# A deformable-convolution, attention and MoE kernel: 16 copies of the sample positions in DRAM, and a token stage whose parts overlap

**Profiler page.** How to read it: one execution, slowest core, us unless ns; L and a number is a source line. 1 busy time by engine, 2 the same in 40 slices (tenths; PEclk the granted TensorE clock), 3 DMA queues, 4 the chain that set the end, 5 groups by cost and what they waited for, 6 DMA issues and landing times. The chain is left out here.

```text
span 1353.4 us, 26003 instructions; the slowest of 8 cores (1341.8 to 1353.4 us)
## 1 busy us (share of the span) xinstructions
PE 1206.9 (89%) x9169; PEld 990.8 (73%) x9169; DVE 1138.8 (84%) x4087; ACT 1040.8 (77%) x1087; POOL 705.2 (52%) x871
## 2 busy tenths in 40 slices
PE   5798889898999899999989999999859699995998
PEld 3788889888889898888989998899847333332344
DVE  7699998999989999999999999999846387876763
ACT  3799898898888888889889799999623577773554
POOL 2899987777777754554454455555334232320000
PEclk9999999999999999999999999999966699996998
DMA  1898999887988888899878799999510000001344
GB/s 39 195 226 215 232 239 229 217 225 215 229 221 224 218 220 226 208 228 229 236 214 217 194 242 222 226 235 236 127 32 1 1 1 1 1 1 63 131 135 139
DMA packets 67995, 226.31 MB, mean 167 GB/s; under 512 B 24193, under 2 KB 26331, under 8 KB 67859
## 3 DMA queue, kind: packets, MB, share of 16 engines
q1 hardware_dynamic: 67864, 224.64, 65.6%
HBM read 221.09 MB, written 3.53 MB: 166 GB/s over the span
## 5 line engine op out<-in xcount | busy, mean ns | idle before, releaser
L507 PE MATMUL t_ps<-tab,hx 112*124 112x116 f32 (+1 forms) x7200 | 843.5, 277 | 67.7 <-DVE acc L832 52.2
L507 PEld LDWEIGHTS t_ps<-tab,hx 112*124 112x124 f32 (+1 forms) x7200 | 813.0, 190 | 106.4 <-DVE acc L832 85.1
L832 DVE CUSTOM_DVE_ANT_0 t_ps<-t_ps,hy 124x261 f32<-124x261 f32 (+1 forms) x1600 | 637.3, 461 | 58.5 <-PE t_ps L507 57.9
L616 ACT ACTIVATE ab<-ab,hat_bias 112x1488 f32<-112x1488 f32 (+1 forms) x336 | 459.6, 1405 | 43.2 <-DMA ab<-px_dram 42.2
L873 POOL TENSOR_TENSOR dy<-iota_y,py 128x522 f32<-128x522 f32 x224 | 221.0, 987 | 300.8 <-DVE hx L789 300.7
L832 DVE DVE_READ_ACCUMULATOR2_ANT acc<- 124x1 f32 (+1 forms) x1600 | 225.1, 141 | 0.0
L897 POOL TENSOR_TENSOR hy<-dy,mask 128x522 f32<-128x522 f32 x224 | 213.5, 974 | 10.7 <-ACT dy L610 7.7
L789 DVE TENSOR_SCALAR hx<-ab 112x1488 f32<-112x1488 f32 (+1 forms) x224 | 209.1, 933 | 10.0 <-ACT ab L616 9.9
L624 ACT ACTIVATE hx<-ab 112x1488 f32<-112x1488 f32 (+1 forms) x112 | 147.0, 1312 | 15.2 <-PE t_ps L507 14.9
L1396 ACT ACTIVATE e<-s_ps 128x1024 f32<-128x1024 f32 x98 | 95.0, 1021 | 42.2 <-PE s_ps L1167 42.1
L606 ACT ACTIVATE dy<-dy 128x1044 f32<-128x1044 f32 (+1 forms) x112 | 108.6, 970 | 18.4 <-POOL dy L873 18.4
(11 more groups left out here) (162 smaller groups left out, 918.0 us busy)
## 6 DMA issues: line engine op xcount, KB each, us to landing
ab<-px_dram SPq DMA_DIRECT2D x192, 651.0 KB, 6.9
ab<-px_dram SPq DMA_DIRECT2D x144, 504.0 KB, 7.4
gates<-g_dram SPq DMA_DIRECT2D x28, 512.0 KB, 6.0
px_dram<-px_raw SPq DMA_DIRECT2D x4, 279.0 KB
x_in<-in_x_dram SPq DMA_DIRECT2D x6, 128.0 KB, 8.6
s_in<-samp_dram SPq DMA_DIRECT2D x6, 128.0 KB, 7.7
out_dram<-o_sb SPq DMA_DIRECT2D x6, 128.0 KB, 6.0
px_dram<-px_raw SPq DMA_DIRECT2D x3, 216.0 KB
```

What stands on the lines that cost most here:

```text
L507: i = nc.tensor.matmul(t_ps[0:m, n % 2, p, 0:YC], hx[:, g % 2, first:first + m], tab[:, g * YC:(g + 1) * YC], start=True, stop=True)
L616: nc.scalar.activation(v, v, ACT.Abs, bias=hat_bias[:, 0:1]).then_inc(s_ab, 1)
L832: i = V.tensor_tensor_reduce(out=tv, in0=tv, in1=hy[0:m, g % 2, l], scale=1.0, scalar=0.0, op0=ALU.mult, op1=ALU.add, accum_out=acc[0:m, g ...
```

**Old kernel.**

- time, median of 3: 1353.29 us
- the profiled execution's own time: 1355.15 us
- its span (slowest core, core 4): 1353.4 us
- spans of the 8 cores: 1341.8 to 1353.4 us
- mean granted TensorE clock of core 4: 0.958
- PE, weight loads: 1206.9 us (89%), 990.8 us (73%)
- DVE, ACT, POOL: 1138.8 us (84%), 1040.8 us (77%), 705.2 us (52%)
- DMA: 226.31 MB, mean 167 GB/s
- HBM read, written: 221.09 MB, 3.53 MB

**Computes.**

```python
# x: (8, 56, 56, 64)
def dcnv3(x, ...):
    xp = x @ inp_w.T + inp_b
    x1 = depthwise_conv3x3(x) + dw_b
    off = (x1 @ off_w.T + off_b).reshape(N, H, W, 16, 9, 2)
    m = softmax((x1 @ mask_w.T + mask_b).reshape(N, H, W, 16, 9))
    sampled = grid_sample_bilinear(groups_of(pad(xp)), positions(off))
    return (sampled * m).sum(points) @ out_w.T + out_b
y = x + dcnv3(layer_norm(x, ln1_g, ln1_b), ...)
h = gelu(layer_norm(y, ln2_g, ln2_b) @ fc1_w.T + fc1_b)
t = y + (h @ fc2_w.T + fc2_b)

# t: (8, 3136, 64), xn = layer_norm(t)
Q, K, V = xn @ Wq.T + bq, xn @ Wk.T + bk, xn @ Wv.T + bv
probs = softmax(einsum('bti,btj->btij', Q, K) / 8)
t = t + einsum('btij,btj->bti', probs, V)

# xf = layer_norm(t)
cw = top-2 of softmax(xf @ gate_w + gate_b), as weights over 8 experts
for e in range(8):
    acc += cw[:, e] * (gelu(xf @ W1[e] + b1[e]) @ W2[e] + b2[e])
t = t + acc
```

**Change tried.** The positions of blocks 1 to 6 are stored 16 times, four copies after each of the groups 9 to 12, and the broadcast to 112 partitions reads copy i for the partitions 7i to 7i+6. Block 0 keeps one copy. In the token stage the order of the pipeline's steps, and the places of the memsets, the bias of x, the first diagonals, the function table loads of ACT and tile 0's first expert work are changed; the last block's samples are stored and loaded by the token stage.

```diff
+COPIES = 16
-            def store_px(pb):
+            def store_px(pb, which):
                 sp.wait_ge(s_xf, pb + 1)
                 n = block_tokens(pb)
-                sp.dma_start(px_dram[pb, :, 0:HG * n]...).then_inc(s_xs, 16)
+                for copy in which:
+                    sp.dma_start(px_dram[pb, copy, :, 0:HG * n]...).then_inc(s_xs, 16)
 
             def spread(u, k):
...
                 if k == 0 and (g == 0 or u == 1):
-                    sp.wait_ge(s_xs, 16 * (pb + 1))
+                    sp.wait_ge(s_xs, 16 * (1 + COPIES * pb))
...
-                src = px_dram[pb, g // 8:g // 8 + 1, first * n:(first + 3) * n]
-                sp.dma_start(third(ab, u, k), src.to_broadcast([KH, 3 * n])).then_inc(s_sp[u % 2][k], 16)
+                src = px_dram[pb, :, g // 8, first * n:(first + 3) * n]
+                if pb == 0:
+                    src = src[0:1].to_broadcast([KH, 3 * n])
+                else:
+                    src = src.unsqueeze(1).to_broadcast([COPIES, KH // COPIES, 3 * n])
+                sp.dma_start(third(ab, u, k), src).then_inc(s_sp[u % 2][k], 16)
...
-                if g == 9 and t + 1 < NBLK:
-                    store_px(t + 1)
+                if 9 <= g < 13 and t + 1 < NBLK:
+                    store_px(t + 1, range((g - 9) * COPIES // 4, (g - 8) * COPIES // 4))
...
-                if g == 6 and t >= 2:
+                if g == 6 and t >= 1:
                     sp.wait_ge(s_store, 16 * (t + 1))
-                    load_samples(t - 1, t - 2)
-            sp.wait_ge(s_store, 16 * NBLK)
-            load_samples(NBLK - 1, NBLK - 2)
-            store_samples(NBLK - 1)
-            sp.wait_ge(s_store, 16 * (NBLK + 1))
-            load_samples(NBLK, NBLK - 1)
+                    load_samples(sp, samp_dram, tokens_in, t)
...
+                    if t == 4 and g % 2 == 0 and g // 2 < NTB:      # POOL, in the sampling stage
+                        if g == 0:
+                            pool.wait_ge(tokens_in.consts_loaded, 16 * len(tokens_in.weights))
+                            pool.wait_ge(s_init, 3)
+                        bias_x(g // 2)
...
         @block.sync                                                 # token stage
         def _(sp):
-            for dst, name in LATE:
+            store_samples(sp, samp_dram, tokens_in, NBLK - 1)
+            for dst, name in LATE[:4]:
+                sp.dma_start(flat(dst[:]), d[name]).then_inc(s_late, 16)
+            sp.wait_ge(tokens_in.samp_stored, 16 * (NBLK + 1))
+            load_samples(sp, samp_dram, tokens_in, NBLK)
+            for dst, name in LATE[4:]:
                 sp.dma_start(flat(dst[:]), d[name]).then_inc(s_late, 16)
...
             for t in range(NTB + 5):                                # TensorE
+                if 0 <= t - 1 < NTB:
+                    out_projection(t - 1)
+                if t < NTB:
+                    samp_transposes(t)
                 if 0 <= t - 2 < NTB:
                     h_transposes(t - 2)
-                if t < NTB:
-                    samp_transposes(t)
-                if 0 <= t - 1 < NTB:
-                    out_projection(t - 1)
+                if 0 <= t - 3 < NTB:
+                    fc2(t - 3)
+                if 0 <= t - 2 < NTB:
+                    fc1(t - 2)
                 if 0 <= t - 5 < NTB:
                     n_transposes(t - 5)
-                if 0 <= t - 2 < NTB:
-                    fc1(t - 2)
-                if 0 <= t - 3 < NTB:
-                    fc2(t - 3)
-                if t == NTB + 3:
+                if t == NTB + 1:
                     project(0)
...
+                if n == T_UNIT:                                     # unit 45 of 49
+                    c_transposes(0)
+                if n == L_UNIT:                                     # unit 46
+                    gate(0)
             sums(NU - 1)
             permute(NG - 2)
+            hidden(0, 0)
+            gate_transposes(0)
             permute(NG - 1)
-            for c in range(-1, NTB + 1):
+            for c in range(NTB + 1):
...
+            A(unread[:], half_power[:, 0:1], ACT.Gelu)              # ACT, ahead of the pipeline
...
+                if t == NTB + 1:
+                    A(unread[:], half_power[:, 0:1], ACT.Exp)
+                if t == NTB + 1:
+                    act.wait_ge(s_late, LATE_CONSTS)
+                    prepare(0)
...
+                if n == T_UNIT:
+                    c_copy(0)
+                if n == L_UNIT + 1:
+                    gate_exp(0)
+            A(unread[:], half_power[:, 0:1], ACT.Gelu)
+            gate_copies(0)
...
-            for t in range(1, NTB + 4):                             # DVE
+            for t in range(1, NTB + 5):
...
+                if t == 2:
+                    zeros_and_ones()
+                if t == NTB + 2:
+                    dve.wait_ge(s_late, LATE_CONSTS)
+                    prepare(0)
+                    first_diagonals()
...
+                if n == L_UNIT + 1:
+                    gate_first(0)
+                if n == L_UNIT + 2:
+                    gate_second(0)
...
+                if n == T_UNIT - 3:
+                    norm_first("c", 0)
+                if n == T_UNIT - 2:
+                    norm_second("c", 0)
...
-    px_dram = nc.dram_tensor("px_dram", (NBLK, 2, HG * TB), F32, kind="Internal").ap()
+    px_dram = nc.dram_tensor("px_dram", (NBLK, COPIES, 2, HG * TB), F32, kind="Internal").ap()
```

More of the change, by code:

```diff
@@ L159, in __init__ @@
         self.samp_stored = sem("samp_stored")
+        self.samp = sb("samp", [LT, 2, NLT, C])
+        self.half_power = sb("half_power", [TP, NT])
+        self.x_biased = sem("x_biased")
+        self.zeroed = sem("token_zeroed")
+        self.sums_collected = sem("unit_added")
 def flat(v):
@@ L185, in of_tile, with token_end, load_samples, store_samples @@
     return v[start:start + m * columns(b)].rearrange("(l p) c -> p l c", p=m)
+def token_end(b):
+    return first_column(b) * TP + rows_of(b) * columns(b)
+def load_samples(sp, samp_dram, tokens_in, done):
+    for b in range(NTB):
+        if block_start(done - 1) < token_end(b) <= block_start(done):
+            m, first = rows_of(b), first_column(b)
+            sp.dma_start(tokens_in.s_in[0:m, first:first + columns(b)], of_tile(samp_dram, b)).then_inc(tokens_in.samp_loaded[b], 16)
+def store_samples(sp, samp_dram, tokens_in, t):
+    sp.wait_ge(tokens_in.sums_collected, (t + 1) * G)
+    m = tile_tokens(t)
+    sp.dma_start(samp_dram[block_start(t):block_start(t + 1)].rearrange("(l p) c -> p l c", p=m),
+                 tokens_in.samp[0:m, t % 2, 0:tiles(t)]).then_inc(tokens_in.samp_stored, 16)
 def conv_stage(nc, d, samp_dram, px_dram, sem, tokens_in):
@@ L226, in conv_stage @@
         zeros = sb("zeros", [LT, NLT, CG])
-        samp = sb("samp", [LT, 2, NLT, C])
+        samp = tokens_in.samp
         with ExitStack() as early:
@@ L247, in conv_stage @@
         s_zero = sem("zeroed")
+        s_init = tokens_in.zeroed
         s_first_tap = sem("first_tap_added")
@@ L276, in conv_stage @@
         s_hy = sem("hy_ready")
-        s_add = sem("unit_added")
+        s_add = tokens_in.sums_collected
         CONSTS = 16 * 10
@@ L362, in _ @@
                 sp.dma_start(dst, src).then_inc(s_const, 16)
-            def store_px(pb):
+            def store_px(pb, which):
                 sp.wait_ge(s_xf, pb + 1)
                 n = block_tokens(pb)
-                sp.dma_start(px_dram[pb, :, 0:HG * n].rearrange("h (r n) -> r h n", n=n),
-                             px_raw[:].rearrange("r (h n) -> r h n", h=2)[:, :, 0:n]).then_inc(s_xs, 16)
+                for copy in which:
+                    sp.dma_start(px_dram[pb, copy, :, 0:HG * n].rearrange("h (r n) -> r h n", n=n),
+                                 px_raw[:].rearrange("r (h n) -> r h n", h=2)[:, :, 0:n]).then_inc(s_xs, 16)
             def spread(u, k):
@@ L381, in spread @@
                 first = g % 8 * P + 3 * k
-                src = px_dram[pb, g // 8:g // 8 + 1, first * n:(first + 3) * n]
-                sp.dma_start(third(ab, u, k), src.to_broadcast([KH, 3 * n])).then_inc(s_sp[u % 2][k], 16)
-            store_px(0)
+                src = px_dram[pb, :, g // 8, first * n:(first + 3) * n]
[4 more added lines that the diff above has]
+                sp.dma_start(third(ab, u, k), src).then_inc(s_sp[u % 2][k], 16)
+            store_px(0, range(1))
             for u in range(2):
@@ L395, in load_x @@
                 sp.dma_start(tokens_in.x_in[0:m, first:first + columns(b)], of_tile(xf, b)).then_inc(tokens_in.x_loaded[b], 16)
[L397 to L412, removed]
             for u in range(GROUPS):
@@ L424, in _ @@
                 if g == 3 and t >= 1:
-                    store_samples(t - 1)
-                if g == 6 and t >= 2:
+                    store_samples(sp, samp_dram, tokens_in, t - 1)
+                if g == 6 and t >= 1:
                     sp.wait_ge(s_store, 16 * (t + 1))
```

(111 more changed lines are left out.)

**Predicted.** The prediction took the compute engines to bound the sampling stage, with DMA close behind. Its sum was 1353 + 3 (copies) - 15 (first joint) - 15 (second joint) = 1326 us, range 1298 to 1372 with 8 chances in 10.

**After the run.** Run time went up by 1.2%.

| | before | changed |
|---|---|---|
| time, median | 1352.99 us (1352.02 to 1355.2, 4 runs) | 1371.82 us (1367.66 to 1391.5, 4 runs) |
| ratio | | 1.0119, 95% interval 1.0083 to 1.0155 |
| HBM read, written | 221.09 MB, 3.53 MB | 221.09 MB, 27.30 MB |

The kernel is slower by 1.2%. The ratio compares fast executions alone, and in these the changed kernel took 1366.4 to 1374.82 us (four runs, median 1368.2, some 15 us more than before), while the profiled execution, which the median of 1371.82 us counts too, was slow (1391.5 us, a granted clock of 0.892 to 0.917 on its cores where the others have 0.946 to 0.957). The loss is 15 to 19 us. The profile after serves here for amounts of data and for what waits for what; lengths are read from the experiments' traces.

A forecast was written before the change was run, and what follows sets the result against it.

The forecast's parts named there:

- What bounds the sampling stage: Sampling stage, 465 to 700 us: compute engines bound it, DMA close behind at a share of 0.88 and 223 GB/s.
- The size of the stores: Sampling stage: writing blocks 1 to 6 sixteen times adds 23.8 MB, an estimated 94 us of all DMA engines.
- Faster reading pays for the stores, "but for 3 us lost": Sampling stage: copies may free engines hindering each other on one px row; this cancels the stores' cost but for 3 us.
- The sign: A smaller broadcast moved 393 GB/s at a full DMA share, so 16 engines on one px row may hinder each other.
- The rival: Sampling stage: reads stay slow, six store bursts delay it 9 to 14 us each, some 70 us; about 1390 us; slower: 0.27.
- half of that: Sampling stage: with half of the some 70 us delay from store bursts, the kernel takes 1358 us.
- much the same slack: Sampling stage: each store burst of 4.6 MB, about 18 us of DMA, meets some 4 us of slack in its four groups.
- The token stage: Token stage: gains surely, an estimated 15 us at the first joint and another 15 us at the second.
- The first: Sampling to attention: reordered pipeline, early biases, memsets, table loads and first diagonals on DVE take an estimated 15 us off.
- The second joint: Attention to experts: tile 0's transposes and gates move into attention for another 15 us, part from the clock not falling.

**Why the prediction was wrong.**

The main cause: the kernel became slower, 1371.82 us instead of a forecast 1326 us, because the 15 additional copies of the x positions put 23.77 MB of stores ahead of the broadcast loads of the sampling stage, on DMA engines that are nearly full there (a share of 0.81 to 0.88 from 465 to 700 us without the copies), and the loads got no faster packets in return. The copies alone, on the kernel before, cost 28 us (1382.54 against 1354.31 us); the token stage's changes alone, with the positions stored once, gain 10 (1344.0 us).

**What bounds the sampling stage (right).** The prediction took the compute engines as the bound, with DMA close behind. From 120 to 150 us DVE is busy 30.00 of 30 us in the kernel before, and the DMA share is 0.90 (0.78 with the token stage's changes alone); with the copies alone DVE falls to 29.25 and the share is 1.00. The groups 0 to 11 of a block, whose loads are issued ahead of its stores, take the time that they took before, to 0.2 us; the loss sits in the groups 12 to 15.

**The size of the stores (amount right, price too high in the mean).** 23.8 MB were forecast, and 23.77 MB came. Their DMA time was put at an estimated 94 us; by the packets' own times it is about 66 us in the mean of 16 engines (on core 4 of the kernel with the copies alone, 71 us of each engine for all packets of the store's two sizes, less 5 before). The load may not be even, though. In the traces each store adds 144 packets of data and 12 of 4 bytes, where a broadcast load has 112 and 16. If there is one small packet for each engine that takes part, the stores run on 12 of the 16 engines, and 66 us in the mean are an estimated 88 us on each of these. The traces do not name a packet's engine, and a store spread over all 16 was not tried, so this is not shown.

**Faster reading pays for the stores, "but for 3 us lost" (wrong, the step that turned the sign).** The forecast took one microsecond of the experts' broadcasts (393 GB/s at a full DMA share) as a sign that 16 engines hinder each other on one row of `px`. With the copies of one block stored and read by all later blocks, a 5952-byte packet took 362 ns in the mean, against 357 and 362 ns in two kernels where all engines read one row, and the blocks that only read kept their length to 1.1 us. So outside the bursts of stores there was no contention on the row for copies to remove. The sign itself did not point to contention: the experts' broadcast also reads a single row of DRAM with all engines. Its 4096-byte packets take 197 ns and the 4608-byte ones of `px` 289 ns in the kernel before (mean of the 8 cores); why is open. The two were then set against each other with no working behind the 3 us; the copies alone cost 28. With all copies stored but only copy 0 read, the kernel took 1379.04 us, and the loss was there in full; the 7 to 11 us by which this is above the changed kernel may be a gain of separate copies within the bursts, or noise, as the intervals overlap.

**The rival (mechanism right, size too large).** The prediction's case for a slower kernel was that stores in four groups of sixteen find only those groups' slack, 70 us in all, or half of that. With the copies alone it was that mechanism, at 24 us in the mean of the cores (the sampling stage ends at 999.6 instead of 975.7 us) and 28 us on the slowest, since the cores end that stage up to 12 us apart where they were 6 apart. With all copies stored and only copy 0 read, the stores cost 35 us (1379.04 against 1344.0 us). When the unread copies were stored at half width, in the same number of packets and issues, 28 of these 35 us went away; when four store instructions were made one, with the same bytes, nothing did (1378.1 us). So it is the bytes' time on the engines, and not the sync engine's issues. The Trainium skill, page "DMA: Bandwidth & Descriptors", section "Queues, rings and completion order", says that on each DMA engine descriptors are consumed in ring order. The traces fit with it: the loads issued behind four stores land after 12.4 us in the median, where they landed after 6.3 in the kernel before. The Trainium skill, same page, section "Issuing engines are not separate DMA queues", says that issuing from several engines saves only the sequencer's time; that was not tried here, and the run with a quarter of the store instructions shows that this time was not what cost.

**Why it was not 70 us.** The forecast gave every burst much the same slack. What a burst costs depends on the block that it falls in: the store has the size of the next block, the slack is that of the present one. By the packets' times 15 copies of a large block (496 tokens) take an estimated 12 us of all engines, and those of a small one (384) 9 us. In the kernel before the engines idle 6.2, 9.3, 8.2, 5.7, 12.4 and 3.9 us in the groups 9 to 14 of the blocks 0 to 5 (mean of the 8 cores). Block 0, with short groups and a large block to store, loses 10 us; the blocks 1 to 3 lose 2 to 3 us each; block 4, with long groups and the small block 5 to store, loses 0.5 us; block 5, with short groups and the small block 6, loses 6. The order fits; that this is all of it is argued and not shown.

**The token stage (right in sign, 30 us forecast, 10 measured).** Both joints, between sampling and attention and between attention and the experts, became shorter, by 7 and 8 us on core 4 and not by 15. The first was sized by PE's idle time in 20 us at a low clock: PE idles 4 us there now and not 12, but it works at a granted clock of 0.66, and from 1020 to 1060 us at 0.54. The gaps between its matmuls were shortened, not closed, and the clock stayed down. The second joint's work did not vanish, it moved into attention, which became 4 us longer (161.0 against 156.7 us), all of it in the last of its 49 units, where tile 0's transposes and gates now stand. Of the 46 us between forecast and measurement (1371.82 less 1326) some 25 are the copies' and 20 the token stage's.

**What to carry to other kernels.**

Before paying for a remedy against contention, measure the contention: copy the data once, let everything read it, and look at the packets' own times. A DMA share of 0.8 to 0.9 is slack only if it lies where the new transfers go; count a burst against the slack of the groups that it falls in, with its size and theirs, since the loads issued behind it landed that much later. And overlap at a joint is worth what the stage that takes the work can hide: subtract what that stage gets longer by.

**What the runs showed of the hardware.**

- 16 DMA engines that broadcast one 5952-byte row of DRAM to 112 partitions are as fast as 16 engines with a copy each: 357 and 362 ns per packet in two kernels with one row, 362 ns with copies, in the mean of 8 cores.
- During a burst of stores a load's packets take hardly longer (4608-byte packets from 120 to 150 us, mean of the 8 cores: 282 ns with the token stage alone, 292 ns with the copies alone), and core 4 moves more in all, 291 GB/s against 226. So the load is late because its packets start late, behind the stores in the same queue; a queue of their own for the stores was not tried.
- What a store cost followed its bytes and not its instructions: 89 ns for a packet of 1984 bytes and 54 ns for one of 992 on core 4, and the kernel took as long with one store instruction per group as with four (1378.1 and 1379.04 us).
- The waits of a burst can also cost clock. From 865 to 895 us on core 4 the kernel with the copies alone shows the row below, with PE busy 23.80 of 30 us; the kernel before and the one with the token stage alone were at 1.00 there, with 28.62 and 28.41 us of PE:

```profile
865.00:895.00 30.00, 23.80 (x179) 23.06 (x178) 22.99 (x93) 25.91 (x26) 12.82 (x18) 0.89 0.86 242
```
